# A two-layer graph network: rows by source loaded in runs of four, cross products by component, weights loaded during the examination

## The diff under test

The row of an edge grows from 325 to 326 numbers: the direction is stored as five numbers x, y, z, x, y behind its place, so the cyclic products can be taken from two windows of it. In the pass by source the four rows of a partition lie one behind the other on chip, with no room between them; the cross products and the spread products go to a second area behind all four rows, and the matmul reads its 384 columns as two pieces of 192. The two factors of the cross product are made by one 384-element product each (there were four products, of 256, 256, 128 and 128), and the subtraction becomes two, of 256 and 128 elements. The one-hot comparison adds the group's base to the ramp inside the instruction, where a 4-element subtraction made a tile for it before. The loads of the weights are issued in the block of the examination, behind its own two loads; the zeroing moves into the block of the constants, and the scaling and multiplying behind the ranks.

```diff
--- before.py
+++ after.py
@@ -30,7 +30,7 @@
 R_DST, R_PLACE, R_SRC, R_SH, R_EA, REC = 0, 1, 2, 3, 8, 12
 CHUNKS = 5
 
-B_Y, B_W4V, B_SRC, B_SH, B_W2V, B_W0, B_DOT, ROW_B = 0, 32, 128, 129, 133, 229, 293, 325
+B_Y, B_W4V, B_SRC, B_SH, B_W2V, B_W0, B_DOT, ROW_B = 0, 32, 128, 129, 134, 230, 294, 326
 W_STRIDE = 256
 MIXED = 96 + D + 96
 H0, WN0, MID0 = 100, 192, 96
@@ -151,13 +151,20 @@
     eng.sem_inc(C["settled"], 1)
 
 
-def constants(nc, C):
+def constants(nc, C, Wn):
 
     ctx = ExitStack()
     with ctx:
         a = Names(nc, ctx, "const")
         done, filled, halved = a.sem("done"), a.sem("filled"), a.sem("halved")
+        cleared = a.sem("cleared")
         block = ctx.enter_context(nc.Block())
+
+        @block.vector
+        def _(dve):
+            for k in ("s1", "v0", "v1", "fc1_1", "fc2_1", "outv_1", "outv_2", "outv_4"):
+                nc.vector.memset(Wn[k][:, :], 0.0).then_inc(cleared, 1)
+            dve.wait_ge(cleared, 8)
 
         @block.gpsimd
         def _(pool):
@@ -194,7 +201,7 @@
             pool.wait_ge(done, 8)
 
 
-def examine_destinations(nc, C, dst_and_end, cols, nb, n_edges, count, unsorted):
+def examine_destinations(nc, C, dst_and_end, cols, nb, n_edges, count, unsorted, loads, weights_in):
 
 
 
@@ -231,6 +238,8 @@
         def _(sp):
             sp.dma_start(keys[:, :], dst_and_end[0:e_pad].rearrange("(p c) -> p c", p=P)).then_inc(loaded, 16)
             sp.dma_start(after[:, :], dst_and_end[1:e_pad + 1].rearrange("(p c) -> p c", p=P)).then_inc(loaded, 16)
+            for to, of in loads:
+                sp.dma_start(to, of).then_inc(weights_in, 16)
 
         @block.gpsimd
         def _(pool):
@@ -1075,60 +1084,56 @@
                 pool.wait_ge(stx[u], 32 * times(u, nb))
 
 
-def prepare_weights(nc, C, Wd, Wn):
+def weight_loads(Wd, Wn):
+
+
+    loads = []
+    for i, m in enumerate(("Ws_l1_a", "Ws_l1_c", "Ws_sc_a", "Ws_sc_c")):
+        loads.append((Wn["s0"][0:MS, i * MS:(i + 1) * MS], Wd["L0_gnn_" + m][:, :]))
...
+    for k, m in (("sa", "Ws_l2_a"), ("sc", "Ws_l2_c"), ("va", "Wv_l2_a"), ("vc", "Wv_l2_c")):
+        loads.append((Wn["l2" + k][0:96, :], Wd["L0_gnn_" + m][:, :]))
+    loads.append((Wn["l3s"][0:96, :], Wd["L0_gnn_Ws_l3"][:, :]))
+    loads.append((Wn["l3v"][0:96, :], Wd["L0_gnn_Wv_l3"][:, :]))
...
+    for c in range(3):
+        for k, at, of in (("outv_2", c, MS), ("outv_4", (c + 1) % 3, MS + MV)):
+            loads.append((Wn[k][at * MV:(at + 1) * MV, c * MV:(c + 1) * MV], Wd["L1_gnn_W_out_v"][of:of + MV, :]))
+    for j in range(2):
+        loads.append((Wn["outv_1"][j * 64:(j + 1) * 64, j * MV:(j + 1) * MV], Wd["L1_gnn_W_out_v"][0:MS, :]))
+    return loads
+
+
+def prepare_weights(nc, C, Wn, loaded, n_loads):
 
 
     ctx = ExitStack()
     with ctx:
         a = Names(nc, ctx, "weights")
-        l2 = {k: a.sb(f"l2{k}", [96, 96]) for k in ("sa", "sc", "va", "vc")}
-        l3s, l3v = a.sb("l3s", [96, MS]), a.sb("l3v", [96, MV])
         l2T = a.sb("l2T", [96, 4 * 96])
         tps, mps = a.ps("t"), a.ps("m")
-        zeroed, loaded, scaled, tr, ev, mm = (a.sem(s) for s in ("zeroed", "loaded", "scaled", "tr", "ev", "mm"))
+        scaled, tr, ev, mm = (a.sem(s) for s in ("scaled", "tr", "ev", "mm"))
         block = ctx.enter_context(nc.Block())
...
-        @block.sync
-        def _(sp):
-            sp.wait_ge(zeroed, 8)
-            for to, of in loads:
-                sp.dma_start(to, of).then_inc(loaded, 16)
-
+        idle(C, block.scalar, block.gpsimd, block.sync)
         @block.vector
         def _(dve):
-            for k in ("s1", "v0", "v1", "fc1_1", "fc2_1", "outv_1", "outv_2", "outv_4"):
-                nc.vector.memset(Wn[k][:, :], 0.0).then_inc(zeroed, 1)
-            dve.wait_ge(loaded, 16 * len(loads))
+            dve.wait_ge(loaded, 16 * n_loads)
             for w, f in ((Wn["s0"][0:MS, 2 * MS:4 * MS], C_S), (Wn["v0"][0:96, 2 * 96:4 * 96], C_S),
                          (Wn["fc2_0"][0:H0, 2 * MS + MV:WN0], 3.0 ** -0.5), (Wn["fc2_1"][:, 160:192], 2.0 ** -0.5),
                          (Wn["fc2_1"][:, 192:224], 3.0 ** -0.5), (Wn["fc2_1"][:, WN1 + 160:WN1 + 192], 2.0 ** -0.5),
@@ -1145,14 +1150,14 @@
 
         @block.tensor
         def _(pe):
-            pe.wait_ge(loaded, 16 * len(loads))
+            pe.wait_ge(loaded, 16 * n_loads)
             for i, k in enumerate(("sa", "sc", "va", "vc")):
-                last = nc.tensor.transpose(tps[0:96, i * 96:(i + 1) * 96], l2[k][:, :], C["ident"][0:96, 0:96])
+                last = nc.tensor.transpose(tps[0:96, i * 96:(i + 1) * 96], Wn["l2" + k][0:96, :], C["ident"][0:96, 0:96])
             last.then_inc(tr, 1)
             pe.wait_ge(ev, 1)
             at = 0
-            for i, w, n in ((0, l3s, MS), (1, l3s, MS), (2, l3v, MV), (3, l3v, MV)):
-                last = nc.tensor.matmul(mps[0:96, at:at + n], l2T[:, i * 96:(i + 1) * 96], w[:, :], start=True, stop=True)
+            for i, w, n in ((0, "l3s", MS), (1, "l3s", MS), (2, "l3v", MV), (3, "l3v", MV)):
+                last = nc.tensor.matmul(mps[0:96, at:at + n], l2T[:, i * 96:(i + 1) * 96], Wn[w][0:96, :], start=True, stop=True)
                 at += n
             last.then_inc(mm, 1)
 
@@ -1955,7 +1960,7 @@
 
                 if not before(i, U):
                     act.wait_ge(out_done[u], k * (16 * TILES))
-                nc.scalar.copy(row[u][:, :, B_SRC:B_SRC + 5], ids[u][:, :, R_SRC:R_SRC + 5]).then_inc(tail_ready, 1)
+                nc.scalar.copy(row[u][:, :, B_SRC:B_SRC + 6], ids[u][:, :, R_SRC:R_SRC + 6]).then_inc(tail_ready, 1)
 
             def take_mixed(i, u, k):
                 act.wait_ge(y_ready, i + 1)
@@ -2112,29 +2117,36 @@
 def edges_gnn1(nc, C, rows_b, table, ints, n, agg):
 
     U = UNROLL
-    CROSS, YSH, WIDE = ROW_B, ROW_B + 96, ROW_B + 192
+    CROSS, YSH, MADE = 0, 96, 192
+    ROWS = TILES * ROW_B
     ctx = ExitStack()
     with ctx:
         a = Names(nc, ctx, "edge1")
-        row = [a.sb(f"row{i}", [P, TILES, WIDE]) for i in range(U)]
+        room = [a.sb(f"row{i}", [P, 2 * (ROWS + TILES * MADE)]) for i in range(U)]
+        row = [x[:, 0:ROWS].rearrange("p (j w) -> p j w", j=TILES) for x in room]
+        own = [x[:, ROWS:ROWS + TILES * MADE].rearrange("p (j w) -> p j w", j=TILES) for x in room]
         hot = [a.sb(f"hot{i}", [P, TILES, P]) for i in range(2)]
-        local = [a.sb(f"local{i}", [P, TILES]) for i in range(2)]
         left = [a.sb(f"left{i}", [P, TILES, 3, MV]) for i in range(2)]
         right = [a.sb(f"right{i}", [P, TILES, 3, MV]) for i in range(2)]
         acc = [a.sb(f"acc{i}", [P, AGG1]) for i in range(U)]
         aps = [a.ps(f"a{i}") for i in range(U)]
         in_ = [a.sem(f"in{i}") for i in range(U)]
         acc_out = [a.sem(f"acc_out{i}") for i in range(U)]
-        local_ready, hot_ready, spread_ready, halves_ready, crossed, summed, acc_ready, zeroed = (
-            a.sem(s) for s in ("local_ready", "hot_ready", "spread_ready", "halves_ready", "crossed", "summed", "acc_ready", "zeroed"))
+        hot_ready, spread_ready, halves_ready, crossed, summed, acc_ready, zeroed = (
+            a.sem(s) for s in ("hot_ready", "spread_ready", "halves_ready", "crossed", "summed", "acc_ready", "zeroed"))
         block = ctx.enter_context(nc.Block())
         idle(C, block.gpsimd)
 
         def direction(u, lo, hi):
             return row[u][:, :, B_SH + lo:B_SH + hi]
 
-        def triple(u, lo):
-            return row[u][:, :, lo:lo + 96].rearrange("p j (c f) -> p j c f", c=3)
+        def triple(x, lo):
+            return x[:, :, lo:lo + 96].rearrange("p j (c f) -> p j c f", c=3)
+
+        def message(u, j):
+
+            first, second = j * ROW_B + B_W2V, ROWS + j * MADE
+            return room[u][:, first:2 * second - first].rearrange("p (t w) -> p t w", t=2)[:, :, 0:MADE]
 
         @block.sync
         def _(sp):
@@ -2150,7 +2162,7 @@
                     sp.wait_ge(summed, i - (U - 1))
                     settle(sp, C)
                 found = load_ints(nc, mybir.EngineType.SP, ints[0:1, bass.ds(i, 1), :].rearrange("o g w -> o (g w)"), limits)
-                sp.dma_start(row[u][:, :, 0:ROW_B], group_rows(rows_b, found[0], G1)).then_inc(in_[u], 16)
+                sp.dma_start(row[u], group_rows(rows_b, found[0], G1)).then_inc(in_[u], 16)
                 if not before(i, LATE1):
 
                     sp.wait_ge(acc_ready, i - LATE1 + 1)
@@ -2170,7 +2182,7 @@
                 act.wait_ge(in_[u], k * 16 + 16)
                 for j in range(TILES):
                     for c in range(3):
-                        last_ = nc.scalar.activation(triple(u, YSH)[:, j, c, :], row[u][:, j, B_Y:B_Y + MV], ACT.Copy,
+                        last_ = nc.scalar.activation(triple(own[u], YSH)[:, j, c, :], row[u][:, j, B_Y:B_Y + MV], ACT.Copy,
                                                      scale=direction(u, c, c + 1)[:, j, :])
                 last_.then_inc(spread_ready, 1)
             loop_pairs(act, n, step, peel=1, step=U)
```

(84 more changed lines are left out.)

## The program it belongs to

```python
# layer 2, for every edge
rhat = edge_attr / norm(edge_attr); sh1 = sqrt(3) * rhat
w0, w1, w2, w3, w4 = split(relu(edge_feature @ W_fc1) @ W_fc2, [64, 128, 160, 192])
xs, xv = s[dst], v[dst]
out0a = w0 * xs
out0b = w3 * (einsum('emi,ei->em', xv, sh1) / sqrt(3))
out1a = (w1 * xs)[:, :, None] * sh1[:, None, :]
out1b = w2[:, :, None] * xv
out1c = w4[:, :, None] * (cross(xv, sh1[:, None, :]) / sqrt(2))
agg = segment_sum(concatenate([out0a, out0b, out1a, out1b, out1c]), src) / 32
out_s = agg_s @ W_out_s + skip_s
out_v = einsum('nmi,mk->nki', agg_v, W_out_v) + skip_v
```

## The kernel as it stood

| | |
|---|---|
| median of 3 executions | 7179.62 us |
| all executions | 7175.7, 7182.31, 7179.62 us |
| profiled execution | 7209.19 us, span 7207.6 us |
| mean granted TensorE clock | 0.971 |
| busy, share of the span | PE 92%, PEld 63%, DVE 82%, ACT 65%, POOL 51% |
| DMA over the span | 1077.63 MB, mean 150 GB/s, 1,104,908 packets |
| pass by source, its row load | 488 issues of 650.0 KB |
| pass by source, its matmuls (PE, 128x384) | 3904 instructions, 1334.8 us busy |

### Its profile

How to read it: one execution, slowest core, us unless ns; L and a number is a source line. 1 busy time by engine, 2 the same in 40 slices (tenths; PEclk the granted TensorE clock), 3 DMA queues, 4 the chain that set the end, 5 groups by cost and what they waited for, 6 DMA issues and landing times. The chain is left out here.

```text
span 7207.6 us, 170928 instructions
## 1 busy us (share of the span) xinstructions
PE 6638.1 (92%) x30921; PEld 4564.2 (63%) x30921; DVE 5884.2 (82%) x15737; ACT 4706.9 (65%) x17656; POOL 3687.2 (51%) x4040
## 2 busy tenths in 40 slices
PE   3929899999999999898999999999999799999998
PEld 1306555555555555577888888888888455554557
DVE  5767688888888888655777777777777799999996
ACT  1934577777777777554555555555555699999994
POOL 0004677777777777633777777777777200000002
PEclk8969899999999999899999999999999899999999
DMA  0034333333333333865666666666665588888888
GB/s 22 0 113 112 76 74 77 79 79 81 83 84 85 87 87 88 62 164 168 195 191 188 190 184 186 183 186 179 182 178 142 149 252 252 251 252 247 250 247 272
DMA packets 1104908, 1077.63 MB, mean 150 GB/s; under 512 B 403728, under 2 KB 1012532, under 8 KB 1104140
## 3 DMA queue, kind: packets, MB, share of 16 engines
q1 hardware_dynamic: 910748, 622.46, 32.9%
q0 software_dynamic: 194096, 454.49, 21.4%
HBM read 716.62 MB, written 622.92 MB: 186 GB/s over the span
## 5 line engine op out<-in xcount | busy, mean ns | idle before, releaser
L1601 POOL DMA_INDIRECT edge_gath<-x,edge_src x1760 | 1701.1, 967 | 614.6 <-issue 543.7
L2104 POOL DMA_INDIRECT rows_by_source<-route_row,route_at x1760 | 1712.3, 973 | 573.7 <-issue 527.7
L2232 PE MATMUL edge_a<-edge_row,edge_hot 128*128 128x384 f32 x3904 | 1334.8, 495 | 85.5 <-ACT edge_row L2173 77.8
L2173 ACT ACTIVATE edge_row<-edge_row 128x32 f32<-128x32 f32 x5856 | 1271.6, 307 | 145.2 <-DMA edge_row<-rows_by_source 141.9
L1739 PE MATMUL edge_a<-edge_msg,edge_hot 128*128 128x384 f32 x3520 | 1269.4, 504 | 0.7 <-DVE edge_acc L1676 0.7
L2232 PEld LDWEIGHTS edge_a<-edge_row,edge_hot 128*128 128x128 f32 x3904 | 701.8, 189 | 717.9 <-issue 266.6
L1739 PEld LDWEIGHTS edge_a<-edge_msg,edge_hot 128*128 128x128 f32 x3520 | 639.7, 192 | 705.5 <-issue 354.4
L1632 ACT ACTIVATE edge_msg<-edge_ws,edge_ids 128x64 f32<-128x64 f32 x3520 | 882.7, 335 | 1.1 <-DVE edge_ws L1711 1.1
L1500 POOL DMA_DIRECT2D out<-node_out x98 | 53.0, 541 | 1489.8 <-DVE node_out L1438 1454.4
L2056 PE MATMUL route_w<-all_fc,route_hid 128*128 128x224 f32 x3520 | 744.0, 354 | 0.3
L1755 PEld LDWEIGHTS edge_w<-all_fc,edge_hid 100*128 100x128 f32 x3520 | 604.4, 192 | 157.1 <-ACT edge_hid L1640 42.0
(11 more groups left out here) (276 smaller groups left out, 12190.3 us busy)
## 6 DMA issues: line engine op xcount, KB each, us to landing
edge_row<-rows_by_source SPq DMA_DIRECT2D x488, 650.0 KB
agg<-edge_acc SPq DMA_DIRECT2D x1368, 192.0 KB
route_node<-mixed SPq DMA_DIRECT2D x880, 80.0 KB
route_feat<-in_feat SPq DMA_DIRECT2D x880, 64.0 KB
node_agg<-agg SPq DMA_DIRECT2D x196, 192.0 KB
edge_gath<-x,edge_src POOLq DMA_INDIRECT x1760
rows_by_source<-route_row,route_at POOLq DMA_INDIRECT x1760
kept<-node_x POOLq DMA_DIRECT2D x98, 176.0 KB
```

Source lines behind the costliest of these rows:

```text
L1601: pool.indirect_dma_start(out=gath[u % SLOTS][:, j, :], out_offset=None, in_=x1, in_offset=bass.IndirectOffsetOnAxis(ap=src[u][:, j:j + 1] ...
L2104: pool.indirect_dma_start(out=rows_b, out_offset=bass.IndirectOffsetOnAxis(ap=at[u][:, j:j + 1], axis=0), in_=row[u][:, j, :], in_offset=N ...
L2173: last_ = nc.scalar.activation(triple(u, YSH)[:, j, c, :], row[u][:, j, B_Y:B_Y + MV], ACT.Copy, scale=direction(u, c, c + 1)[:, j, :])
L2232: last_ = nc.tensor.matmul(aps[u][:, 0:AGG1], hot[v][:, j, :], row[u][:, j, B_W2V:WIDE], start=j == 0, stop=j == TILES - 1)
```

## On the chip

Faster: a run takes 0.59% less time than it did.

The changed kernel takes 7140.41 us (median of 4 executions, 7136.01 to 7142.69) against 7180.97 us before (4 executions, 7175.7 to 7186.69): a ratio of 0.9941, 95% interval 0.9925 to 0.9957, or 41 us less. The prediction said 7104 us, 76 us less, with a range of 7075 to 7148.

What follows compares the result with a forecast made beforehand. In the pass by source VectorE was taken as the bound (392 of 400 us busy), TensorE close behind. 7179.6 - 54 (pass) - 24 (start) = 7102 us, stated as 7104; range 7075 to 7148.

Steps and rivals of the forecast that it cites:

- the start: Before the edge passes: weights' loads issued in the examination's block, 28 to 29 us; 5 us scaling later; 24 us saved.
- the case in which TensorE alone holds the group at its old 2.8 us: Pass by source: TensorE with its small stalls holds 2.8 us, leaving only the start's gain, about 7150 us.
- VectorE's own pace: Pass by source: VectorE's work for a group of 512 edges falls from 2.77 to about 2.62 us.
- TensorE's floor: Pass by source: TensorE's unbroken pace, 2.69 us a group, becomes the floor once VectorE falls below it.
- The step that failed: waits for rows: Pass by source: longer packets take away small waits for rows; group at 2.71 us, 488 groups save 54 us.
- The way the prediction feared most: Pass by source: three-operand comparison or two-piece matmul half a microsecond slower, group 3.1 us, about 7300 us; chance of slower 0.04.

## Looking back

### Why the prediction was right in its range, and its gain nearly twice too large

**What happened.** The change gave 41 us (7181 to 7140): 22 to 24 from the start and 20 from the pass by source. The forecast was 24 and 54, a time of 7104 in a range of 7075 to 7148. The main cause of the small gain in the pass is that its pace was not VectorE's to set. Four row buffers feed the engines, and a buffer is loaded again only when the matmuls of its group are done. That round takes 11.17 us in the mean, a quarter of it is the measured 2.79 us a group, and the stores of the accumulators lengthen it because they make row loads land late. VectorE's own work fell from 2.74 to 2.66 us a group, but its waits for rows went from 19 to 43 us in 1100 us. With eight row buffers, and no instruction changed on any computing engine, the pass took 1300 us in place of 1359 and the kernel a ratio of 0.9848 in place of 0.9941; with four buffers but no stores the pass took 1303. That the time still fell in the range owes something to luck. The range reached up to 7148, near the 7150 of the case in which TensorE alone holds the group at its old 2.8 us. The group did stay at 2.79, and the time came within 8 us of that edge, but it was the row buffers that held it and not TensorE.

**The start.** The prediction had the issue of some 50 small loads, 28 us, take over the length of the examination's block (28 to 29 us), with 5 us of scaling left for later and 24 us saved. The block lasted 28.6 us, the scaling 4.7, and the next common point of the two timelines came 23.7 us sooner. The kernel with only this part of the change measured a ratio of 0.9969 (0.9959 to 0.998), 22 us. Right in each term.

**VectorE's own pace.** Predicted 2.62 us down from 2.77, measured 2.66 down from 2.74, from start to start. The 2.77 was busy time over groups. The term that missed is the comparison. It was left at its old price, but in the form with three operands it takes 0.66 us from start to start where it took 0.60 with two, over the same 512 elements. Of the 0.08 us that the dropped 4-element subtraction gave back, 0.06 went there. With eight row buffers the groups run at exactly these paces, 2.74 us in the old form and 2.66 in the new: there VectorE does set the pace.

**TensorE's floor.** Predicted 2.69 us, from 32 matmuls in 10.84 us. That stretch had small stalls within it, hidden because a matmul's record (485 ns) is longer than the distance to the next (322 ns). Eight of 322 ns make 2.58 us, and the closest groups of the changed kernel start 2.58 us apart. With enough buffers the pass ran at 2.66 us, which is VectorE's pace, so TensorE's is no longer than that. The Trainium skill, in "Trainium Kernel Development and Optimization", section Performance Expectations, calls matmul busy time a bad metric since matmuls are pipelined. The traces agree: TensorE was shown busy 387 us of 400 at 2.82 us a group, and 400 of 400 at 2.65. This step cost the forecast nothing.

**The step that failed: waits for rows.** The prediction took VectorE's work, with small waits on top, for what held the group at 2.82 us. It put the new group at 2.71 us, 54 us in all, because VectorE would fall below TensorE and longer packets would take the small waits away. The packets did get cheaper: 200 ns for 5216 bytes against four times 56, and a load 4.26 us in the median against 4.55. But the group came only to 2.79 us, because the round of a row buffer had no term in the sum.

In the means of the 430 loads between 5750 and 6950 us the round is 4.40 us of load, 0.29 until ScalarE begins, 2.65 of ScalarE's twelve activations, 0.35 until the matmuls begin, 2.79 of matmuls and 0.69 until SyncE issues the next load: 11.17 us, where four groups at VectorE's 2.66 us are 10.64. Even with the medians, 4.26 us for the load among them, the round is 10.75 us and leaves nothing over. The hand-overs and short queues between the engines, which no busy time shows, are 1.3 us of it.

VectorE works beside ScalarE on the same rows, and in the changed kernel its products were, by the records, the last thing that the matmuls waited for in about 2% of the groups (27% before), so a shorter VectorE only waits longer. Taking 0.20 us more from VectorE shows it plainly: spared 78 us, it waited 72 us longer for rows, and the group took 2.82 us. VectorE was busy 392 us of 400 before the change, and looked like the bound. The new pass was worth 20 us with four buffers and 39 us with eight. With the rows split into four packets again and all else kept, the pass was 13.6 us longer but the kernel's ratio only 0.0009 higher (0.9950 against 0.9941, with overlapping intervals), so how much of the 20 us the long packets gave is not settled.

**Why loads are late.** Without the stores of the accumulators the loads took 3.93 us in the mean and not 4.40, the slowest tenth over 4.07 us and not 5.35, and the round came to 10.66 us, VectorE's pace again. In the Trainium skill, "Trainium Kernel Development and Optimization", section Key Constraints, it is said that DMAs of all issuing engines run on the same 16 DMA engines and interleave. Here both kinds are issued by one engine, and the run without stores agrees that the stores hold the loads up. Whether "the store's bytes take the engines" or "the load waits behind it in order" was not separated. Nor is it only the loads next to a store that are late: of the loads with no store issued from 1.5 us before them until they landed, the slowest tenth took over 5.3 us too. The DMA share of 0.77 in the pass gave no warning of it: a mean over the stretch doesn't show when a single load lands.

**What stays open.** With eight row buffers the stores also go out sooner, since SyncE no longer stands in front of a buffer that is in use. No wait of VectorE for a store shows in either trace, and the row loads landed no sooner (4.59 us in the mean against 4.40), but the two effects were not run apart. The kernel with less VectorE work had a pass 12 us longer than the changed kernel's; its loads landed later, 4.58 us in the mean, and why they did is not known. The way the prediction feared most, a comparison or a two-piece matmul half a microsecond slower, did not come: the matmuls kept their 322 ns from start to start.

### What to carry to other kernels

When several engines are all over 90% busy in a loop, work out the round of a buffer (load, every reader, reload, and the hand-overs and queues between engines, here 1.3 us in all) and set it against the number of buffers times the pace that you hope for; if less than the spread of the load's landing is left over, a faster engine buys waits and not time. Look at the mean and the slowest tenth of the landings, not only at the median or the DMA share, and ask which rare transfer, a store every fifth group here, stretches them. Such changes can be worth more together than apart: over the old pass with four buffers, the new pass alone gained 20 us, eight buffers alone 39, and both 79.

### What the runs showed of the hardware

A VectorE instruction's duration in the records is not its price. An operation on two tensors over 384 elements is recorded with 549 ns before, 563 after, 540 with eight buffers and 681 without the stores, while the distance to the next start is 0.47 us in each stretch without a wait. The extra was about the same for each VectorE instruction of a run, as in these rows of the groups from 5750 to 6850 us (line, what, count, busy us, mean ns, idle us). With eight row buffers:

```profile
L2213 DVE TENSOR_TENSOR edge_left<-edge_row 128x384 f32<-128x384 f32 x414 | 223.5, 540 | 0.0
...
L2225 DVE TENSOR_TENSOR edge_row<-edge_left,edge_right 128x128 f32<-128x128 f32 x413 | 112.6, 273 | 0.0
```

Without the stores:

```profile
L2207 DVE TENSOR_TENSOR edge_left<-edge_row 128x384 f32<-128x384 f32 x413 | 281.3, 681 | 1.4 <-DMA edge_row<-rows_by_source 1.4
...
L2219 DVE TENSOR_TENSOR edge_row<-edge_left,edge_right 128x128 f32<-128x128 f32 x412 | 171.5, 416 | 0.0
```

Both ran at 2.65 to 2.66 us a group. Where durations overlap, sums are to be made from start to start. These distances were the same in all traces looked at, with four buffers and with eight: 0.20 us for an operation on two tensors over 128 elements, 0.335 over 256, 0.47 over 384, 0.60 for the comparison over 512, and 0.66 for it in the form with three operands. And one packet of 5216 bytes took 200 ns, 26 bytes a nanosecond, where one of 1300 took 56, 23 bytes a nanosecond: 11% less time for the same rows.
